# Gates of the last expert layer from DRAM rows, y rows two taps ahead, and four moves in the order of work

**Profiler page.** One profiled execution on the slowest core, in us unless ns is written; L12 is line 12 of the kernel. 1 busy time (PEld: TensorE's weight loads), 2 busy tenths in 40 slices (PEclk: granted clock), 3 DMA queues, 4 the chain that ended last, 5 costly groups with the idle time before them and its releaser, 6 DMA issues.

```text
span 491.7 us, 8293 instructions
## 1 busy us (share of the span) xinstructions
PE 455.8 (93%) x3026; PEld 209.1 (43%) x3026; DVE 289.5 (59%) x421; ACT 283.2 (58%) x532; POOL 25.1 (5%) x52
## 2 busy tenths in 40 slices
PE   8699997899999899779999999999989999999996
PEld 3366653543333566434444444444532333333331
DVE  2758886246656489837677767777274333333333
ACT  4736676344463557764544444442757777777774
POOL 2100400000100111300000000000000000000000
PEclk9979999789999979899999999999999999999999
DMA  8300000000000000000000000000000000000000
GB/s 293 129 3 0 0 0 1 0 1 1 0 1 1 2 0 1 1 1 1 1 0 1 1 1 1 0 3 1 1 0 1 0 21 2 21 1 0 23 0 21
DMA packets 3069, 6.66 MB, mean 14 GB/s; under 512 B 224, under 2 KB 2400, under 8 KB 2912
## 3 DMA queue, kind: packets, MB, share of 16 engines
q1 hardware_dynamic: 3040, 6.24, 3.4%
HBM read 5.20 MB, written 1.05 MB: 13 GB/s over the span
## 4 chain that ended last, share of the span: by engine, by line
PE 74%; DVE 15%; ACT 7%; issue 3%; DVEq 0%; ACTq 0%
PE PS L813 13%; PE PS L866 12%; PE PS L880 12%; PE PS L709 6%; DVE sq L1448 4%; PE PS L639 3%; PE PS L582 3%; PE PS L791 3%; PE PS L401 2%; PE PS L656 2%; PE PS L405 2%; PE PS L483 2%; PE PS L801 2%; DVE HT L1425 1%; PE PS L871 1%
## 5 line engine op out<-in xcount | busy, mean ns | idle before, releaser
L1448 DVE TENSOR_TENSOR sq<-PS,Z 128x1024 f32<-128x1024 f32 x72 | 88.0, 1224 | 38.0 <-PE PS L801 35.4
L1163 ACT ACTIVATE arena<-PS,W 128x512 f32<-128x512 f32 x128 | 77.6, 688 | 32.8 <-PE PS L866 32.7
L813 PE MATMUL PS<-sq,IK 128*64 128x256 f32 x576 | 78.0, 391 | 5.4 <-DVE sq L1448 2.8
L1516 DVE SCALAR_TENSOR_TENSOR arena<-PS,W,arena 128x512 f32<-128x512 f32 x32 | 24.0, 751 | 73.7 <-PE PS L880 70.9
L866 PE MATMUL PS<-XN,W 64*128 64x512 f32 x256 | 64.1, 616 | 0.5 <-ACT arena L1163 0.5
L880 PE MATMUL PS<-arena,W 128*64 128x512 f32 x256 | 62.2, 605 | 0.0
L1124 ACT ACTIVATE Z<-PS 128x512 f32<-128x512 f32 x72 | 42.9, 596 | 29.7 <-PE PS L791 14.9
L813 PEld LDWEIGHTS PS<-sq,IK 128*64 128x64 f32 x576 | 35.5, 136 | 32.4 <-DVE sq L1448 14.8
L1087 ACT ACTIVATE IK<-PS 128x512 f32<-128x512 f32 (+1 forms) x40 | 22.0, 555 | 42.3 <-PE PS L709 42.3
L866 PEld LDWEIGHTS PS<-XN,W 64*128 64x128 f32 x256 | 21.9, 186 | 40.0 <-ACT arena L1163 25.0
L1358 DVE SCALAR_TENSOR_TENSOR arena<-PS,nbi,arena 128x512 f32<-128x512 f32 x32 | 22.6, 746 | 22.1 <-PE PS L639 22.0
(11 more groups left out here) (167 smaller groups left out, 596.4 us busy)
## 6 DMA issues: line engine op xcount, KB each, us to landing
W<-pack SPq DMA_DIRECT2D x1, 1568.0 KB, 11.8
X<-x SPq DMA_DIRECT2D x4, 256.0 KB, 4.5
out<-X SPq DMA_DIRECT2D x4, 256.0 KB, 2.1
W<-pack SPq DMA_DIRECT2D x1, 776.0 KB, 8.5
W<-pack SPq DMA_DIRECT2D x1, 742.0 KB, 7.0
W<-pack SPq DMA_DIRECT2D x1, 419.5 KB, 5.7
s<-sel SPq DMA_DIRECT2D x1, 352.0 KB, 11.7
W<-pack SPq DMA_DIRECT2D x1, 192.0 KB, 2.4
```

The lines of the kernel that those rows point to most:

```text
L813: last = mm(PS[i * C:(i + 1) * C, 7, u * NPX:(u + 1) * NPX], IK[:, u, i, h, k * C:(k + 1) * C], M[:, s, i, h, :], start=(k == 0 and h == 0 ...
L1163: fn(H[:, n % 8, :], bank(UP_BANKS[2 * c + i]), ACT.Gelu, bias=w("mb1")[:, 2 * e + c:2 * e + c + 1])\
L1448: tt(M[:, s, :, :, :], PS[:, 2 + 2 * s:4 + 2 * s, :].rearrange("r i (h n) -> r i h n", h=HALF), bc(hx[:, s, :, :], 2, HALF), ALU.mult).the ...
L1516: stt(zw[:, g % 2, :], bank(3 + g % 2), w("mb2")[:, g:g + 1], wrep[:, g % 2, :], ALU.add, ALU.mult)\
```

**Timings so far.**

| what | value |
| --- | --- |
| median of 3 runs | 491.96 us (491.3 to 492.33) |
| profiled execution, its own time | 493.99 us |
| its span in the trace | 491.7 us |
| mean granted TensorE clock | 0.971 |
| PE busy | 455.8 us (93%) |
| VectorE busy | 289.5 us (59%) |
| ScalarE busy | 283.2 us (58%) |
| chain that ended last | PE 74%, DVE 15%, ACT 7%, issue 3% |
| attention / first experts | about 22 to 86 us / 86 to 165 us |
| offsets and hats / taps | about 165 to 212 us / 212 to 344 us |
| last norm and gates / last experts | about 344 to 358 us / 358 to 491 us |

**Task.**

```python
x = x + L0_conv(ln_c(x))          # q softmax over channels, k softmax over pixels, context = k v
t = t + L0_ffn(ln_t(t))           # 8 experts 64 -> 64 -> 64 -> 64
x = x + L1_conv(ln_c(x))          # offsets and masks from a 3x3 conv, bilinear samples, 9 taps
t = t + L1_ffn(ln_t(t))

def L1_conv(x):                   # per image
    py, px = base + offset        # 9 taps per pixel
    sampled = bilinear_sample(x, py, px) * sigmoid(mask)
    return einsum('ckhw,ock->ohw', sampled, w)

def L1_ffn(x):
    top_w, top_i = top_k(xf @ Wg + bg, 2)
    w_dense = one_hot(top_i, 8) * softmax(top_w)
    for e in range(8):            # 64 -> 256 -> 64, gelu
        out = out + w_dense[:, e:e+1] * (gelu(xf @ W1[e] + b1[e]) @ W2[e] + b2[e])
```

**Modification.** It does six things. (1) Spreading of y rows stands two taps ahead of the gather, and M has three buffers (two of `sq`, one of `XN`). (2) The x hats lie in the offset tensor one column further, so that x and y of the same tap are in different row tiles. (3) The first two x columns are spread and copied before the last pairs' hats; y rows of taps 0 and 1 follow the hats. (4) In the last stage only quad 0 takes its gates by selector matmuls and ScalarE copies. The gates of quads 1 to 3 are transposed in float32, written to DRAM (`gate_rows`), and each is loaded by two DMAs broadcast over 64 partitions, into four slots. (5) The keys of pair 0 are turned before the queries and values of pair 1 are projected. (6) The second up pair of expert 0 stands ahead of the logits of quads 2 and 3; one norm product of the hats stage and some projection copies change places.

```diff
 def x_column(i, k):
-    return 2 * K2 + i * K2 + (k - 1) % K2
+    return 2 * K2 + i * K2 + k
...
+        wbc = IK[:, :, :, :, :].rearrange("r u i h n -> r (u i h n)")[:, 0:SLOTS * QN].rearrange("r (s n) -> r s n", s=SLOTS)
+        GR = XP[0:2 * E1, :, :, :].rearrange("r p h w -> r (p h w)")[:, 0:(QUADS - 1) * QN]\
+            .rearrange("r (q n) -> r q n", q=QUADS - 1)
...
-        M = sq[:, :, :].rearrange("r (s i) (h n) -> r s i h n", s=2, h=HALF)
+        M = [m.rearrange("r (i h n) -> r i h n", i=2, h=HALF) for m in
+             (sq[:, 0:2, :].rearrange("r s n -> r (s n)"), sq[:, 2:4, :].rearrange("r s n -> r (s n)"), XN[:, 0:2 * QN])]
...
+            sp.wait_ge(v_gr, QUADS - 1)
+            sp.dma_start(gates_out, GR[:, :, :]).then_inc(s_gr, 16)
+            sp.wait_ge(s_gr, 16)
+            def gate_of(n):
+                if n >= SLOTS:
+                    sp.wait_ge(v_z, E1 + n - SLOTS + 3)
+                for i in range(2):
+                    row = i * E1 + n % E1
+                    sp.dma_start(wbc[i * C:(i + 1) * C, n % SLOTS, :],
+                                 gates_out[row:row + 1, n // E1, :].broadcast_to([C, QN])).then_inc(s_wb[n % SLOTS], 16)
...
-            for p in range(2):
-                project_k(p, p)
-                project_qv(p, p)
-                if p == 0:
-                    pe.wait_ge(v_u, QUADS)
-                    fill(2, 7)
+            project_k(0, 0)
+            project_qv(0, 0)
+            pe.wait_ge(v_u, QUADS)
+            fill(2, 7)
+            project_k(1, 1)
             pe.wait_ge(v_xn, QUADS)
-            turn_round(0, 0)
+            turn_keys(0, 0)
+            project_qv(1, 1)
+            turn_queries(0, 0)
...
+            for p in range((PAIRS - 3) // 2 * 2, PAIRS):
+                if p == PAIRS - 2:
+                    pe.wait_ge(s_sel, 16)
+                    pe.wait_ge(a_off, PAIRS)
+                    spread_x(0)
+                    spread_x(1)
+                ahead(p, p % 2)
+                if p + 3 >= PAIRS:
+                    fill(2, 6)
...
-            pe.wait_ge(a_hat, 3)
-            pe.wait_ge(a_off, PAIRS)
-            spread_x(0)
-            spread_x(1)
+            pe.wait_ge(a_hat, 3 * PAIRS - 2)
+            spread_y(0)
             pe.wait_ge(a_hat, 3 * PAIRS)
-            spread_y(0)
+            spread_y(1)
             for t in range(PAIRS * K2):
                 p, u, k = t // K2, t // K2 % 2, t % K2
                 if t + 2 < PAIRS * K2:
                     spread_x(t + 2)
-                if t + 1 < PAIRS * K2:
-                    spread_y(t + 1)
+                if t + 2 < PAIRS * K2:
+                    spread_y(t + 2)
                 gather(p, u, k)
...
+            def gate_rows(q):
+                if q > 1:
+                    pe.wait_ge(v_gr, q - 1)
+                for t in range(4):
+                    ins = nc.tensor.transpose(PS[0:2 * E1, 7, t * P:(t + 1) * P],
+                                              gw[:, 8 * q + 2 * t:8 * q + 2 * t + 2, :].rearrange("r t e -> r (t e)"),
+                                              w("ident"))
+                ins.then_inc(p_gr, 1)
             up(0, 0)
+            pe.wait_ge(v_xn, 3 * QUADS + 3)
+            up(0, 1)
             for q in range(2, QUADS):
                 pe.wait_ge(v_xn, 3 * QUADS + q + 1)
                 last = logits1(q)
             last.then_inc(p_g, 1)
-            up(0, 1)
...
-                    if g > GATES_LATE:
+                    if GATES_LATE < g < E1:
                         gates(g)
...
+                if GATES_LATE <= g < GATES_LATE + QUADS - 1:
+                    gate_rows(g - GATES_LATE + 1)
...
             for p in range((PAIRS - 3) // 2 * 2 + 1, PAIRS):
+                if p == PAIRS - 1:
+                    columns(0, 0, 0)
+                    columns(0, 0, 1)
                 ahead(p, p % 2)
             hats(PAIRS - 1)
...
-                        elif not first or e > GATES_LATE:
+                        elif first and e > GATES_LATE:
                             gates(q, e - 1)
...
                 dve.wait_ge(p_rep, p * K2 + k + 1)
                 dve.wait_ge(a_hx, p * K2 + k + 3)
-                dve.wait_ge(p_S, p * K2 + k + 1)
-                tt(M[:, s, :, :, :], PS[:, 2 + 2 * s:4 + 2 * s, :].rearrange("r i (h n) -> r i h n", h=HALF),
+                if not (isinstance(p, int) and p * K2 + k < 3):
+                    dve.wait_ge(p_S, p * K2 + k)
+                tt(M[k % 3], PS[:, 2 + 2 * s:4 + 2 * s, :].rearrange("r i (h n) -> r i h n", h=HALF),
...
+                    if first:
+                        dve.wait_ge(a_wr, g + 2)
+                        gate = wrep[:, g % 2, :]
+                    else:
+                        dve.wait_ge(s_wb[g % SLOTS], (q * (E1 // SLOTS) + (g // SLOTS + 1 - E1 // SLOTS)) * 32)
+                        gate = wbc[:, g % SLOTS, :]
+                    stt(zw[:, g % 2, :], bank(3 + g % 2), w("mb2")[:, g:g + 1], gate, ALU.add, ALU.mult)\
                         .then_inc(v_z, 1)
...
+                    if first and GATES_LATE <= g + 1 < GATES_LATE + QUADS - 1:
+                        n = g + 1 - GATES_LATE
+                        dve.wait_ge(p_gr, n + 1)
+                        nc.vector.tensor_copy(GR[:, n, :], PS[0:2 * E1, 7, :]).then_inc(v_gr, 1)
```

More of the change, by code:

```diff
@@ L57 @@
 GATES_LATE = 2
+SLOTS = 4
 NT = PAIRS * HALF
@@ L224, in metaformer @@
         hx = Z[:, 4 * NPX:8 * NPX].rearrange("r (s i n) -> r s i n", s=2, i=2)
-        M = sq[:, :, :].rearrange("r (s i) (h n) -> r s i h n", s=2, h=HALF)
-        GB = Z[:, 0:NT * P // 2].bitcast(F16).rearrange("r (t n) -> r t n", t=NT)
-        GT = Z[:, NT * P // 2:NT * P].bitcast(F16)
+        M = [m.rearrange("r (i h n) -> r i h n", i=2, h=HALF) for m in
+             (sq[:, 0:2, :].rearrange("r s n -> r (s n)"), sq[:, 2:4, :].rearrange("r s n -> r (s n)"), XN[:, 0:2 * QN])]
+        GB = Z[:, 0:2 * P].bitcast(F16).rearrange("r (t n) -> r t n", t=4)
+        GT = Z[:, 2 * P:4 * P].bitcast(F16)
         PS = ctx.enter_context(nc.psum_tensor("PS", [P, 8, 512], F32))
@@ L237, in metaformer @@
         s_sel = sem("s_sel")
+        p_gr, v_gr, s_gr, s_wb = sem("p_gr"), sem("v_gr"), sem("s_gr"), [sem(f"s_wb{n}") for n in range(SLOTS)]
+        gates_out = nc.dram_tensor("gate_rows", [2 * E1, QUADS - 1, QN], F32).ap()
         g_pad = sem("g_pad")
@@ L307, in _ @@
             sp.dma_start(s16[:, :], sel16_in).then_inc(s_sel, 16)
-            for q in range(QUADS):
+            sp.wait_ge(v_gr, QUADS - 1)
[8 more added lines that the diff above has]
+                                 gates_out[row:row + 1, n // E1, :].broadcast_to([C, QN])).then_inc(s_wb[n % SLOTS], 16)
+            for n in range((QUADS - 1) * E1):
+                gate_of(n)
+                if n % E1 == 4:
+                    q = n // E1
+                    sp.wait_ge(v_xm, q + 1)
+                    sp.dma_start(out_v[:, 2 * q:2 * q + 2, :], X_p[:, 2 * q:2 * q + 2, :]).then_inc(s_out, 16)
+            for q in range(QUADS - 1, QUADS):
                 sp.wait_ge(v_xm, q + 1)
@@ L447, in project_qv, with turn_keys @@
                             last.then_inc(p_qv, 1)
-            def turn_round(p, u):
+            def turn_keys(p, u):
                 pe.wait_ge(a_ek, p + 1)
@@ L464, in turn_round, with turn_queries @@
                 last.then_inc(p_ekTm, 1)
+            def turn_queries(p, u):
                 pe.wait_ge(v_qn, p + 1)
@@ L519, in _ @@
                     context_out(p, u)
-                    turn_round(p + 1, 1 - u)
+                    turn_keys(p + 1, 1 - u)
+                    turn_queries(p + 1, 1 - u)
                     project_qv(p + 2, u)
@@ L541, in _ @@
             context_out(PAIRS - 2, 0)
-            turn_round(PAIRS - 1, 1)
+            turn_keys(PAIRS - 1, 1)
+            turn_queries(PAIRS - 1, 1)
             pe.wait_ge(g_sc, 2)
@@ L754, in _ @@
             pe.wait_ge(v_id, 1)
[L756 to L775, removed]
             def of_hat(ch):
@@ L793, in spread_x, with ahead @@
                 last.then_inc(p_rx, 1)
+            def ahead(p, u):
+                if not (isinstance(p, int) and p + 2 >= PAIRS):
+                    to_pixel_rows(p + 2, u)
+                if not (isinstance(p, int) and p + 3 >= PAIRS):
+                    offsets(p + 3, 1 - u)
+                hats(p, u)
+            with pe.Fori(0, (PAIRS - 3) // 2) as b:
+                for u in range(2):
+                    ahead(b * 2 + u, u)
+            for p in range((PAIRS - 3) // 2 * 2, PAIRS):
[7 more added lines that the diff above has]
+                    fill(2, 6)
             def spread_y(t):
@@ L805, in gather @@
             def gather(p, u, k):
-                t, s = p * K2 + k, (u + k) % 2
+                t = p * K2 + k
                 pe.wait_ge(v_M, t * 2 + 6)
@@ L813, in gather @@
                         last = mm(PS[i * C:(i + 1) * C, 7, u * NPX:(u + 1) * NPX], IK[:, u, i, h, k * C:(k + 1) * C],
```

(74 more changed lines are left out.)

**Predicted.** The prediction took TensorE to bound both stages mainly touched, with short gaps where another engine holds it. Its terms, 4.5 + 0.5 + 5.0 - 3.3 + 2.3 + 0.5 = 9.5 us won, gave 482.5 us, range 478.5 to 487 us.

**After the run.** The kernel now needs 2.9% less time.

The changed kernel takes 476.87 us (median of 4 runs, 475.79 to 480.23) against 492.14 us (4 runs, 491.3 to 492.75) of the kernel before. That is 15.3 us less by the medians. The ratio of the runs is 0.9708, with a 95% interval of 0.9675 to 0.9741, which is 2.9% faster (2.6 to 3.3%). The forecast was 482.5 us with a range of 478.5 to 487 us, so the direction held and the gain was 5.6 us larger.

A forecast was written before the change was run, and what follows sets the result against it.

The forecast's parts named there:

- the tap loop: Nine-tap sampling loop: y rows two taps ahead and three product buffers keep VectorE ahead of TensorE; 4.5 us won.
- the gates from DRAM: Last expert stage: gates of 24 of 32 experts come by DMA; forecast together with the moved up pair at 4.0 us.
- the early turn of the keys: Attention start: turning pair 0's keys early, put together with the reordered hats at 0.5 us won.
- the residual add: Sampling loop, each pair's end: it still holds the next pair's first gather, so that gap stays; no size given.
- The entry of the loop: Before the sampling loop: second x column's 0.69 us wait for ScalarE goes, ScalarE delayed a little; 0.5 us won.
- Gate matmuls: Expert loop: the 0.21 us gate matmul between up and down groups goes for 24 experts; 5.0 us won.
- Added transposes: Last stage: three added groups of four float32 transposes, priced at 1.09 us each; 3.3 us lost.
- Turning of the gates and the up pair moved forward: Last stage's entry: twelve float16 transposes and most gate copies go, up pair moves forward; 2.3 us won.
- The hats, with the keys in the 0.5 us: Hats stage: the reordered hats, put together with the early turn of the keys at 0.5 us won.
- The way to end slower: Expert steps: broadcast loads over 16 us make VectorE wait on every slot, 29 us added, 511 us; chance of slower 0.05.

**Why the direction held and the size missed.**

The kernel became 15.3 us faster (492.14 to 476.87 us), and I had forecast 9.5 us. The main cause of the measured outcome is three separate gains of about 5 us each: the tap loop, forecast at 4.5 us, the gates from DRAM, forecast together with the moved up pair at 4.0 us, and the early turn of the first keys, forecast at next to nothing. Put alone into the kernel before, the early turn of the first keys gave 4.8 us (interval 3.8 to 6.7), the new tap loop 5.3 us (3.3 to 8.9) and the gates from DRAM 5.2 us (2.8 to 8.4). By the traces, whose single stages are sharper than whole times, they are worth 6.1, 3.7 and 4.6 us. Gains of 1.5 us at the hats and 1.1 us at the loop's entry come on top; 2.5 us go with the moved up pair and 0.6 us with a later start. That makes 13.9 us, where the spans of the two traces differ by 13.8. That the three medians add up to exactly 15.3 us is closer than their intervals allow one to claim.

**The step that failed: the early turn of the keys, put at part of 0.5 us.** I read the chain of waits there, which lists long pieces, and never looked at TensorE's own timeline at the start of the attention. It shows TensorE idle for 2.56 us, waiting for ScalarE to copy the turned keys of pair 0, because the queries and values of pair 1 were projected ahead of the turn and ScalarE took up pair 1's softmax first: the copy started at 23.43 us, and at 19.46 us in the changed kernel. After the idle stretch the granted clock fell to 1.2 GHz: the mean from 22 to 36 us was 0.76, and one step of the attention loop, from one group of context products to the next, took 9.23 us. With the keys turned early the wait is gone, the mean is 1.00 and the step takes 6.50 us. This is shown from both sides: without the early turn the changed kernel takes 481.91 us, 5.0 us more; the early turn alone takes the kernel before from 490.76 to 485.93 us, 4.8 us less. The gain has two parts. In the traces about 3 us is the shorter chain and about 3 us is the clock: three dummy matmuls in the gap, with the wait kept, brought the second context product 3.1 us forward and the mean clock to 1.00, and the whole kernel to 488.9 us, 1.9 us less (0.2 to 3.5). So the clock's part is shown in one trace and only just in the times. The Trainium skill, "TensorE: Matmul & The Clock Gate", Part 1, says that the throttled state is the default and that activity releases it. By that rule filler work should keep the clock as well as useful work does, and the trace with the dummies agrees (1.00 instead of 0.76). The size of the clock's part changes between executions: in four traces with this order of work the means were 0.88, 0.76, 0.76 and 0.63, and the first loop step took 7.7, 9.2, 9.2 and 10.2 us.

**The tap loop, 4.5 us forecast.** The mechanism was right: VectorE's product no longer waits for y rows. Gathers without a projection were 1.34 and 1.58 us apart in turn and are now 1.34 us apart, except at a pair's end. Two such gaps of 0.24 us in each of 8 pairs make 3.8 us. By the traces the loop gained 3.7 us, of 129.7 us, and the same 3.7 us when it was changed alone. I had forecast that the residual add would stay in the way, and it does: 0.35 us of TensorE idle at each pair's end.

**The entry of the loop, 0.5 us forecast, 1.1 us measured in the trace.** Copying the first two x columns early did delay ScalarE a little (its next hats start 0.4 us after VectorE has them ready), but VectorE's first product follows the last hats 3.4 us after their transposes start instead of 4.4 us.

**Gate matmuls, 24 x 0.21 = 5.0 us forecast.** The expert step went from 3.99 to 3.78 us as said. From the last up group to the end took 7.9 us before and 7.1 us now. Two of the 24 gate matmuls are in that, so some 0.4 us came on top: before, the last one stood between the last two down groups and waited for ScalarE's gate copy. About 0.3 us was lost where quad 1 begins, at an up group of 2.26 us instead of 1.92, right behind ScalarE's last gate copy; why was not tested.

**Added transposes, 3.3 us forecast, 1.6 us measured.** Here I read the wrong row. The row of 1.09 us that I took for four float32 transposes is the four context products of the attention; the context products are plain matmuls, which the trace records twice each, eight records for four. The real transposes of keys in the same timeline are four records and take 0.66 us, the next work starting 0.59 us after they start. The added ones took 0.54 us a group, three times. This error made the forecast 1.7 us too slow.

**Turning of the gates and the up pair moved forward, 2.3 us gain forecast.** Two things are mixed here. The smaller turning of gates gains 1.1 us: with only the gates changed, and the up pair in its old place, first logits to the up group of expert 4 took 21.25 us against 21.80 before, with 0.54 us of new transposes inside. The early up pair goes the other way. It pushes the logits of the last two quads back by 0.9 us (they end 3.9 us behind the stage's first up product, not 3.0), and VectorE's last step ahead of ScalarE's tanh starts 0.85 us later (7.64 us behind the same product instead of 6.79). The gelus of expert 1, which stand behind the tanh, then hold TensorE for 1.64 us ahead of the up groups of expert 2. With the old order these groups followed the work ahead of them at once, and the one wait listed was 0.49 us, for gelus of expert 0; they started 8.45 us behind the first up product and now start 9.31 us behind it, 0.9 us later. In the profiled execution the clock dropped behind that wait too (mean 0.93 over the stretch), and it took 23.76 us, 2.5 us more than the 21.25. So the term forecast at 2.3 us of gain came out at 1.4 us of loss in the trace. That the move costs time as a whole is not shown: with the old order put back the kernel took 474.9 us, 2.0 us less, but its interval overlaps that of the change, and that run's own trace had a slow clock in this place (0.80).

**The hats, with the keys in the 0.5 us.** The stretch gained 1.5 us by the trace. ScalarE now makes the first part of pair 0's hats ahead of three projection copies: it starts at 161.86 us, 7.1 us after TensorE's last norm product of that stage begins (154.78 us), and not 11.3 us after it (171.57 and 160.28 us) as before. The clock rose as well, from 0.88 to 0.96 over the stretch. This was not run alone, so which of the two made the gain stays open.

**The way to end slower did not come about.** I had feared that loads reading one row 64 times over would take more than 16 us. They landed in 3.0 us (median of 48). The list of waits from 361 to 470 us names no DMA among what VectorE's gate products waited for, only TensorE, and in one wait of 1.7 us ScalarE's gate copy; TensorE works 89.97 of the 90 us from 376 to 466 us. L1566 is VectorE's product with the gate, L912 down, L1207 the gelu, L898 up; the numbers are us in total, times and the longest:

```profile
DVE arena L1566 <- PE PS L912: 57.7, 25, 2.7
ACT arena L1207 <- PE PS L898: 36.6, 26, 2.0
```

**What to carry to other kernels.**

Before pricing a reordering as "small", look at the idle brackets of the bounding engine exactly where it acts: here a 2.56 us wait of TensorE carried a further 3 us of slow clock behind it in the trace, and so was worth twice its length. Where a chain cannot be shortened, cheap matmuls into a free bank may recover the clock part alone; here they gave 1.9 us (0.2 to 3.5). And check which source line a row belongs to before using it as a price: four plain float32 matmuls took 1.09 us and four transposes of the same shape 0.59 us. Last, moving work forward on one engine can delay another that feeds it later: the early up pair put off the up groups of expert 2 by 0.9 us in the trace.

**What the runs showed of the hardware that was not expected.**

- An idle time of TensorE of 2.56 us was followed by several us at 1.2 GHz, and the mean granted clock of the same 14 us differed between traces with the same order of work there (0.63, 0.76, 0.88). Over whole executions the clock moves the kernel's time: in 18 runs of the kernel before, the fastest (487.34 us) had a mean granted clock of 0.992 and the slowest (493.31 us) 0.978.
- Four float32 transposes with a 16-column stationary operand (128x16 to 16x128) took 0.54 us, against 0.59 us with 128 columns, and four float32 matmuls of 128x128 took 1.09 us.
- A load of 128 KB that repeats one DRAM row of 2 KB over 64 partitions landed in 3.0 us (median of 48) with the DMA engines 0.26 busy, and TensorE's steps beside them kept their 3.78 us.
